# The inputs of a recurrence: 128x32 matmuls by step, or 128x128 matmuls over pairs of slots

**Profile.** The page is one execution under the profiler, slowest core; times in us unless marked ns, Lnnn a source line. Parts: engine busy times, 40 slices in busy tenths (PEclk is TensorE's granted clock), DMA queues, the critical chain, the costliest instruction groups (busy, mean ns, idle before and its releaser), DMA issues.

```text
span 4066.0 us, 177778 instructions
## 1 busy us (share of the span) xinstructions
PE 3938.3 (97%) x64922; PEld 3194.4 (79%) x64922; DVE 2471.7 (61%) x10709; ACT 1441.1 (35%) x5316; POOL 1364.2 (34%) x3105
## 2 busy tenths in 40 slices
PE   5799999999999999999999999999999969999998
PEld 4578888888888888888888888888888856666665
DVE  7677777777777777777777777777777721111111
ACT  7533333333333333333333333333333312222222
POOL 5324444444444444444444444444444420000000
PEclk8899999999999999999999999999999969999999
DMA  4200000000000000000000000000000001111111
GB/s 155 55 7 11 11 10 11 10 10 11 10 11 10 10 11 10 11 10 10 15 11 11 10 10 11 10 11 10 10 11 10 7 24 41 46 41 46 41 46 52
DMA packets 218878, 87.89 MB, mean 22 GB/s; under 512 B 139953, under 2 KB 205905, under 8 KB 218705
## 3 DMA queue, kind: packets, MB, share of 16 engines
q1 hardware_dynamic: 215168, 83.91, 8.0%
q10 hardware_dynamic: 3664, 3.37, 0.3%
HBM read 53.70 MB, written 33.55 MB: 21 GB/s over the span
## 4 chain that ended last, share of the span: by engine, by line
PE 93%; DVE 3%; issue 2%; POOL 1%; ACT 1%; ACTq 0%; DVEq 0%; POOLq 0%
PE bank L829 25%; PE bank L887 12%; PE bank L817 11%; PE bank L880 8%; PE bank L955 7%; PE bank L968 7%; PE bank L848 7%; PE bank L951 4%; PE bank L859 3%; PE bank L922 3%; PE bank L868 2%; PE bank L907 1%; PE bank L853 1%; DVE STX L560 1%; PE bank L929 1%
## 5 line engine op out<-in xcount | busy, mean ns | idle before, releaser
L829 PE MATMUL bank<-WHH,H 128*32 128x128 f32 x32768 | 1107.7, 276 | 8.7 <-DVE H L622 8.6
L829 PEld LDWEIGHTS bank<-WHH,H 128*32 128x32 f32 x32768 | 832.8, 109 | 216.1 <-issue 93.0
L817 PE MATMUL bank<-WIH,INP 128*32 128x128 f32 x16384 | 635.5, 273 | 1.5 <-DVE INP L657 1.5
L487 ACT ACTIVATE HTOK<-bank 128x128 f32<-128x128 f32 x1024 | 279.3, 273 | 788.6 <-PE bank L829 777.2
L646 DVE SCALAR_TENSOR_TENSOR ACC<-bank,GR,ACC 128x128 f32<-128x128 f32 x1792 | 549.2, 343 | 2.0 <-ACT ACC L494 1.4
L968 PEld LDWEIGHTS bank<-Y,VT 128*128 128x128 f32 x2048 | 315.1, 191 | 249.9 <-ACT Y L539 249.9
L817 PEld LDWEIGHTS bank<-WIH,INP 128*32 128x32 f32 x16384 | 468.8, 110 | 1.8 <-DVE INP L657 1.8
L955 PE MATMUL bank<-INP 128*128 128x384 bf16 (+1 forms) x1546 | 459.9, 354 | 0.5 <-DVE ACC L741 0.5
L745 DVE TENSOR_SCALAR bank<-INP,SH 128x512 f32<-128x512 f32 x66 | 49.7, 754 | 621.8 <-ACT Y L539 620.6
L968 PE MATMUL bank<-Y,VT 128*128 128x32 f32 x2048 | 412.3, 284 | 0.9 <-ACT Y L539 0.9
L539 ACT ACTIVATE Y<-bank 128x32 f32<-128x32 f32 x1024 | 201.8, 197 | 521.0 <-PE bank L968 521.0
(11 more groups left out here) (143 smaller groups left out, 7289.3 us busy)
## 6 DMA issues: line engine op xcount, KB each, us to landing
CI<-in_x SPq DMA_DIRECT2D x64, 256.0 KB, 2.8
XR<-in_x SPq DMA_DIRECT2D x32, 512.0 KB, 5.3
lt_rows<-LC SPq DMA_DIRECT2D x256, 64.0 KB, 1.6
XR<-lt_rows SPq DMA_DIRECT2D x32, 512.0 KB, 3.2
out<-X SPq DMA_DIRECT2D x8, 2048.0 KB, 8.7
WHH<-in_w_hhT ACTq DMA_DIRECT2D x1, 1024.0 KB
X<-in_conv_w ACTq DMA_DIRECT2D x1, 576.0 KB
WIH<-in_w_ihT ACTq DMA_DIRECT2D x1, 512.0 KB
```

Of the source, the lines that this page charges most:

```text
L487: nc.scalar.activation(HTOK[:, :], bPRE[t % 2][:, 0:128], ACT.Tanh).then_inc(tanh_done, 1)
L817: mm(pre[B * j:B * j + B, 0:128].rearrange("p (k i) -> p k i", k=KH), INP[:, par, k, t * B:(t + 1) * B], of_group(WIH[:, k, :], j), start= ...
L829: last = mm(bPRE[t % 2][B * j:B * j + B, 0:128].rearrange("p (k i) -> p k i", k=KH), H[:, ph, k, pt, :], of_group(WHH[:, k, :], j), start= ...
```

**Starting point.**

| quantity | value |
|---|---|
| time, median of 3 runs | 4070.49 us |
| profiled execution: its own time, its span | 4067.71 us, 4066.0 us |
| TensorE matmuls (PE) busy | 3938.3 us, 97% |
| TensorE weight loads (PEld) busy | 3194.4 us, 79% |
| VectorE (DVE) busy | 2471.7 us, 61% |
| ScalarE (ACT) busy | 1441.1 us, 35% |
| GpSimd (POOL) busy | 1364.2 us, 34% |
| share of PE in the chain of work that ended last | 93% |
| of it the recurrent matmuls (L829), the input matmuls (L817) | 25%, 11% |
| mean granted TensorE clock | 0.985 |

**Task.**

```python
seq = jnp.transpose(xn, (0, 2, 3, 1)).reshape(B, H * W, C)            # B=32, H*W=1024, C=128
inp = tanhshrink(jnp.einsum('blc,ic->bli', seq, w_in) + b_in)          # 256 wide
xgate = jnp.einsum('bli,hi->blh', inp, w_ih) + b_ih + b_hh             # 512 wide
def step(h, xg):
    h_new = jnp.tanh(xg + h @ w_hh.T)
    return (h_new, h_new)
```

**Patch.** The inputs of two slots (256 tokens) are now made with the weights as the stationary side: 4 output blocks of 128 by 2 halves of the contraction, 256 columns each, into two PSUM banks. ScalarE adds the bias (a column for each partition) while it writes them to SBUF in an order of step, block, image. VectorE transposes 512 columns of that into a PSUM bank for each slot, and the recurrent matmuls add to it. The matmuls of z and of the last projection, tanhshrink, the gather and the spill also go over 256 tokens once in two slots; the bias copies of ScalarE are gone. The convolution lies wholly in one slot of a pair and the input matmuls in the other; all six expert matmuls stand behind the fourth step. The recurrence lags by one more slot, the last stage by two.

```diff
-LAG = dict(z=0, rnn=1, moe=2, put=3, conv=PER_ROW + 3, ln=PER_ROW + 5, wx=PER_ROW + 6)
+LAG = dict(z=0, rnn=2, moe=3, put=4, conv=PER_ROW + 4, ln=PER_ROW + 6, wx=PER_ROW + 8)
...
 # ScalarE
-                        act.wait_ge(tanh_done, STEPS * g + t + 1)
-                        bias(t)
+                def gates_in(from_bank, j0, ready):
+                    for j in (j0, j0 + 1):
+                        last = nc.scalar.activation(
+                            XGS[:, :, j, :], from_bank[:, 2 * TOK * (j - j0):2 * TOK * (j - j0 + 1)].rearrange(
+                                "p (t b) -> p t b", b=B), ACT.Identity, bias=BG[:, j:j + 1])
+                    last.then_inc(ready, 1)
...
                 step(1)
+                if "z" in on and s == 1:
+                    act.wait_ge(xga_ps, (i >> 1) + 1)
+                    act.wait_ge(pre_set, i - 1)
+                    gates_in(bZ, 0, xga_sb)
                 step(2)
+                if "z" in on and s == 1:
+                    act.wait_ge(xgb_ps, (i >> 1) + 1)
+                    gates_in(bC, 2, xgb_sb)
...
 # VectorE
+                def inputs_of_slot(par):
+                    nc.vector.transpose(bPRE[par][:, :], XGS[:, STEPS * par:STEPS * (par + 1), :, :].rearrange(
+                        "p t j b -> p (t j b)")).then_inc(pre_set, 1)
...
                 state(0)
+                if "rnn" in on and s == 0:
+                    inputs_of_slot(1)
...
                 state(3)
+                if "z" in on and s == 1:
+                    dve.wait_ge(xgb_sb, (i >> 1) + 1)
+                    inputs_of_slot(0)
...
 # TensorE
-                    for k in range(KI):
-                        for j in range(KH):
-                            mm(pre[B * j:B * j + B, 0:128].rearrange("p (k i) -> p k i", k=KH),
-                               INP[:, par, k, t * B:(t + 1) * B],
-                               of_group(WIH[:, k, :], j), start=False, stop=False, skip_group_check=True)
+                def gates_in(to, j0, j):
+                    for k in range(KI):
+                        last = mm(to[:, 2 * TOK * (j - j0):2 * TOK * (j - j0 + 1)], WIH[:, k, 128 * j:128 * j + 128],
+                                  INP[:, k, :], start=(k == 0), stop=(k == KI - 1))
+                    return last
...
                     if "rnn" in on:
-                        if not (isinstance(i, int) and i == 1 and t == 0):
+                        if t == 0:
+                            pe.wait_ge(pre_set, g + 1)
+                        if not (isinstance(i, int) and i == LAG["rnn"] and t == 0):
                             pe.wait_ge(h_sb, STEPS * g + t)
...
-                    if t < STEPS - 1 and "rnn" in on:
-                        inputs(t + 1, 1 - s)
-                    if t == STEPS - 1 and "z" in on:
-                        pe.wait_ge(inp_ready, i + 1)
-                        inputs(0, s)
...
+                if "z" in on and s == 1:
+                    pe.wait_ge(inp_ready, (i >> 1) + 1)
...
+                    for j in (0, 1):
+                        last = gates_in(bZ, 0, j)
+                    last.then_inc(xga_ps, 1)
                 step(2)
...
+                    gates_in(bC, 2, 2)
...
+                if "z" in on and s == 1:
+                    gates_in(bC, 2, 3).then_inc(xgb_ps, 1)
+                if "conv" in on and s == 0:
+                    taps(split + 5, 3 * TAPS).then_inc(conv_ps, 1)
+                step(3)
+                if "moe" in on:
...
+                    for p in range(6):
+                        last = expert_part(p)
+                    last.then_inc(moe_ps, 1)
```

More of the change, by code:

```diff
@@ L85, in metaformer @@
         G0, B0, G1, B1 = (sb(n, [128, 1]) for n in ("G0", "B0", "G1", "B1"))
-        BG = sb("BG", [128, 128])
+        BG, BG2 = (sb(n, [128, KH]) for n in ("BG", "BG2"))
         IDRW = sb("IDRW", [128, 128 + NE])
@@ L100, in metaformer @@
         XIN = sb("XIN", [128, 2, TOK])
-        TH = sb("TH", [128, KI, TOK])
-        INP = sb("INP", [128, 2, KI, TOK])
+        INP = sb("INP", [128, KI, 2 * TOK])
+        XGS = sb("XGS", [128, 2 * STEPS, KH, B])
         HTOK = sb("HTOK", [128, 128])
@@ L111, in metaformer @@
         T3C = sb("T3C", [128, 2 * TOK])
-        LC = sb("LC", [128, TOK])
+        LC = sb("LC", [128, 2 * TOK])
         CCH, CCL = (sb(n, [128, 2 * IMGS, WW + 2 * PAD], F32R) for n in ("CCH", "CCL"))
@@ L160, in metaformer @@
         eb_zero, quad_ready = sem("eb_zero"), sem("quad_ready")
-        bias_ready, pre_open = sem("bias_ready"), sem("pre_open")
+        pre_open, pre_set = sem("pre_open"), sem("pre_set")
+        xga_ps, xgb_ps, xga_sb, xgb_sb = (sem(n) for n in ("xga_ps", "xgb_ps", "xga_sb", "xgb_sb"))
         bias_in = sem("bias_in")
@@ L184, in metaformer @@
         WARM, WARM_PIECE = (512, 384), (384,)
-        ZEROF = INP[:, :, :, :].rearrange("p a k n -> p (a k n)")
-        ZERO = INP[:, 0, :, :].rearrange("p k n -> p (k n)").bitcast(BF16)
+        ZEROF = INP[:, :, :].rearrange("p k n -> p (k n)")
+        ZERO = INP[:, 0, :].bitcast(BF16)
         HALF = WW // 2
@@ L198, in metaformer @@
                    (RB[:, :], router_b.partition_broadcast(128))]
-        for m in range(KH):
-            weights += [(dst[32 * m:32 * m + 32, :].rearrange("p (k i) -> p k i", k=KH),
-                         of_group(src, m)[0].partition_broadcast(32)) for dst, src in ((BG, b_ih), (BG2, b_hh))]
+        col_weights = [(dst[:, :], src.rearrange("o (j p) -> p (o j)", j=KH)) for dst, src in ((BG, b_ih), (BG2, b_hh))]
         late_weights = [(EB4[32 * q:32 * q + NE, :], expert_b) for q in range(4)]
-        W_LD = 16 * (len(weights) + len(late_weights))
+        W_LD = 16 * (len(weights) + len(late_weights) + len(col_weights))
         sp_waits, pool_waits, dve_waits = sem("sp_waits"), sem("pool_waits"), sem("dve_waits")
@@ L273, in row @@
             def row(r, between=None):
[L275 to L279, removed]
+                for u in range(PER_ROW // 2):
+                    wait_first(sp, lc_sb, PER_ROW * r + 2 * u + 2, sp_waits)
+                    sp.dma_start(lt_rows[bass.ds(some_row(r), 1), :, 2 * u * TOK:2 * (u + 1) * TOK
+                                         ].rearrange("r c n -> (r c) n"), LC[:, :]).then_inc(spilled, 16)
+                    if u == 3 and between:
                         between()
@@ L305, in _ @@
             row(HH - 1)
-            wait_first(sp, spilled, 16 * GROUPS, sp_waits)
+            wait_first(sp, spilled, 8 * GROUPS, sp_waits)
             def four_rows(q, loads):
@@ L376, in _, with gather @@
             rstd(R0, V0, MV0, EPS_BN, r0_ready)
[L378 to L382, removed]
+            def gather(p):
+                nc.gpsimd.tensor_copy(XIN[:, :, :].rearrange("p a (s b) -> p (a s) b", s=STEPS),
+                                      X[:, :, bass.ds((p & (GROUPS // 2 - 1)) * 2 * STEPS, 2 * STEPS)
+                                        ].rearrange("p b s -> p s b")).then_inc(xin_ready, 1)
             pool.wait_ge(norm_done, 64)
-            gather(0, 0)
+            gather(0)
             pool.wait_ge(ys_zero, 1)
@@ L407, in slot @@
                                             ).then_inc(cc_ready, 1)
-                if "z" in nxt:
-                    wait_first(pool, z_ps, i, pool_waits)
-                    gather(i + 1, 1 - s)
+                if "z" in nxt and s == 1:
+                    wait_first(pool, z_ps, (i >> 1) + 1, pool_waits)
+                    gather((i >> 1) + 1)
                 if "moe" in on:
@@ L441, in _ @@
             pool.wait_ge(x3_ready, GROUPS // 2)
-            nc.gpsimd.memset(INP[:, :, :, :], 0.0).then_inc(zero_ready, 1)
+            nc.gpsimd.memset(INP[:, :, :], 0.0).then_inc(zero_ready, 1)
             nc.gpsimd.memset(YS[:, WW - 1, :], 0.0).then_inc(y2, 1)
@@ L451, in _ @@
                 act.dma_start(dst, src).then_inc(w_ld, 16)
+            for dst, src in col_weights:
+                act.dma_start(dst, src, allow_slow_non_contiguous=True).then_inc(w_ld, 16)
             act.wait_ge(eb_zero, 1)
@@ L471, in _ @@
             act.wait_ge(bias_in, 1)
[L472 to L478, removed]
-                bias(t)
             def slot(i, s, on, nxt):
-                g, o, n, q, l = i - 1, i - LAG["moe"], i - LAG["put"], i - LAG["conv"], i - LAG["ln"]
+                g, o, n, q, l = i - LAG["rnn"], i - LAG["moe"], i - LAG["put"], i - LAG["conv"], i - LAG["ln"]
                 def step(t):
@@ L486, in step @@
                         act.wait_ge(pre_ready, STEPS * g + t + 1)
-                        nc.scalar.activation(HTOK[:, :], bPRE[t % 2][:, 0:128], ACT.Tanh).then_inc(tanh_done, 1)
-                        act.wait_ge(tanh_done, STEPS * g + t + 1)
-                        bias(t)
+                        nc.scalar.activation(HTOK[:, :], bPRE[s][:, 128 * t:128 * t + 128], ACT.Tanh
+                                             ).then_inc(tanh_done, 1)
+                def gates_in(from_bank, j0, ready):
```

(95 more changed lines are left out.)

8 lines of the change are left out of this document (1 added, 7 removed).

**Predicted.** TensorE was taken to bound the pipeline of slots. A pair 0.2 us longer over some 128 pairs gave 26 us, two more slots of lag a few; the forecast was 4095 us, range 4010 to 4175.

**Outcome.** Run time went up by 2.2%.

The changed kernel took 4157.8 us (median of 4 runs, 4154.19 to 4158.42) beside 4069.88 us before: 88 us slower, ratio 1.0216 with a 95% interval of 1.0198 to 1.0234. The clock does not explain it: the mean granted TensorE clock is 0.983 (0.985 before), and 1.00 in every stretch of the pipeline that was looked at in either trace.

The account below looks back on a forecast made before the run.

Parts of the forecast that it names:

- TensorE bounds the pipeline, and the exchange of narrow for wide matmuls is about even: Pipeline of slots: TensorE is the bound; 3.7 us of narrow input matmuls a pair give way to 3.4 to 3.9 us.
- TensorE waits 0.17 us for the state at the border: Slot border before the change: TensorE was said to wait 0.17 us for the state in a slot of 11.92 us.
- At the slot border WOUT waits for ScalarE's LC copy, since nothing fills that time any more: Behind a slot's first step: without 0.46 us of input matmuls ahead of WOUT, TensorE waits for the copy freeing its bank.
- In every second slot the first step also awaits a 0.7 us transpose: First step of every second slot: awaits VectorE's 512-column transpose, estimated 0.7 us, on top of the state's 0.31 us.
- I put the pair at 0.2 us longer: over some 128 pairs 26 us: Sum over a pair of slots: 0.92 us lost at borders, 3.4 added against 2.8 removed elsewhere, put at 0.2 us longer.
- Two more slots of lag add a few: Whole pipeline: two more slots of lag were said to add a few us beside the 26 us of the pairs.
- The way to the other side: Slot border: transpose hides behind six expert matmuls, 0.17 us waits vanish; pair about 0.5 us shorter, 4010 us; faster 0.33.

**Why the prediction was wrong.**

It forecast a slower kernel and named the right place, and it was wrong about the size: 25 us were forecast (4095 us from 4070), 88 were measured (4157.8), though the range of 4010 to 4175 us held the time. The main cause of the loss is a wait at the slot border: the output projection of the recurrence (WOUT) now waits for a ScalarE copy that frees its PSUM bank, worth 52 of the 88 us. The step that failed is the sum over a pair of slots: it was put at 0.2 us longer and is 0.58 us longer. Below, the odd slot of a pair is the one with the wide input matmuls, the even one that with the convolution.

- **TensorE bounds the pipeline, and the exchange of narrow for wide matmuls is about even.** The second half held: 3.7 us of narrow loads in a pair of slots gave way to 3.8 us for the wide ones, the waits of 0.33 us for the narrow loads behind them included. The first half was too simple. TensorE had work for all of the steady stretch, but the next limit was close: with all narrow input matmuls left out of the kernel before, it took 3893.5 us, 1.4 us a pair less and not 3.7. The chain of router norm, softmax, tanh and state transpose came right behind (the weight loads then waited 0.83 us for the state in each first step), and so did VectorE's norm behind the convolution (waits of up to 0.52 us in the third). A removed block therefore buys less than its length, while the wide blocks stand in steps where the state is ready some 0.8 us before TensorE is; that they cost their whole length there was not tried.
- **TensorE waits 0.17 us for the state at the border.** A misreading. In the changed kernel, at the border into the odd slot, the state is transposed at 2010.24 us and the last weight load ends at 2010.77, and the narrow loads still start 0.17 us later, at 2010.94. The 0.17 us stand between wide and narrow loads whether the state is there or not. The sum of the forecast does not use them; its way to a faster kernel, in which they vanish, does.
- **At the slot border WOUT waits for ScalarE's LC copy, since nothing fills that time any more.** Right, and it is the main cause of the measured outcome: WOUT's loads stand still for 0.54 us in the odd slot (0.20 us before) and for 0.27 us in the even one. With WOUT written to an idle bank, so that it needs no copy, and nothing else moved but the waits for the two banks, the changed kernel took 4105.7 us: 52 of the 88 us, and 0.40 us of a pair.
- **In every second slot the first step also awaits a 0.7 us transpose.** Right: it took 0.68 us, and the loads stood still for 0.39 us, 0.17 us of them as before. Cutting it to 128 columns (the inputs of three of the four steps left out), with WOUT moved, took 35 us off the kernel (4131.8 to 4096.4 us), and 0.24 us off a pair.
- **"I put the pair at 0.2 us longer: over some 128 pairs 26 us".** This is the step that failed. The pair is 0.58 us longer. The prediction's own terms said so: 0.92 us lost again at the borders, 3.4 us added against 2.8 us removed elsewhere, less 0.1 us for the joined z and last projection, make 0.5 us; why it then says 0.2 it does not tell. Two terms were also off, one each way: the wide blocks were put at 3.4 us, the low end of its own 3.4 to 3.9, and take 3.8 with the two waits of 0.33 us for narrow loads behind them; the borders take back 0.40 + 0.24 = 0.64 us, not 0.92. With these, 3.8 - 3.7 - 0.1 + 0.64 make about 0.6 us (the 0.1 us was not measured).
- **"Two more slots of lag add a few".** Also too small, and not in the 4095 (4070 and 26 are 4096 already): the first recurrent step starts 11.2 us later and the stretch after the last one is 4.8 us longer, 16 us in all. The second of these is less certain: in four kernels whose last part is that of the kernel before, the stretch took 818 to 823 us.
- **The way to the other side, the transpose hidden behind the six expert matmuls,** did not come about: the weight loads of the experts and of three transposes end at 2022.53 us, the 512-column transpose at 2022.79.

Put together, 52 us for the copy, 35 us for the transpose and 16 us at the two ends are 103 us, more than the 88 measured. In the steady stretch the same two waits are 0.64 us of a pair, and the pair is 0.58 us longer: without them the remaining exchange would be even to within 0.06 us, as forecast. The waits were not taken away together, and the transpose was shortened, not hidden; that much stays argued. Not tried either: the changed kernel with the experts in their former places, and with part of the wide matmuls left out.

**What to carry to other kernels.**

Work on a busy engine that stands between two waits is partly filler: before taking it away, look at what the engine would wait for last at that spot (here a PSUM copy on ScalarE and a chain of small VectorE and GpSimd operations), and expect the gap down to it, not the length of the work. When matmuls of 32 columns already run side by side on the column groups, the full-array form costs about the same (here 3.8 us in place of 3.7); what it changes is where in the order the work stands and who must finish before whom. When an experiment moves a wait, check the next trace for what the moved wait now holds up: here it hid half of the gain.

**What the runs showed of the hardware.**

At each change between narrow (128x32) and wide (128x128) weights the weight loads stood still: 0.20 us before a wide load behind a recurrent step, and in the other direction 0.33 us behind the wide fp32 matmuls of 256 columns, 0.37 us behind the experts' matmuls of 512 columns, and 0.12 to 0.17 us behind the others, the slot's last transposes among them (0.17). The change kept eight such borders each way in a pair and put wide fp32 matmuls of 256 columns ahead of three of them. It also took away the two behind the experts, of which this row of the kernel before is one:

```profile
1999.54 0.81 PEld L829 LDWEIGHTS bank<-WHH,H 128*32 128x32 f32 x32 [0.37 <-issue]
```

From 1500 to 2500 us the waits before the narrow loads add up to 1.60 us of a pair before and 1.95 us after the change; 0.22 us of the difference are the wait for the 512-column transpose, so the new waits behind wide matmuls cost 0.12 us of a pair on balance, a small part of the 0.58. The Trainium skill, page "TensorEngine Tiling (Array Packing)", section "Tiling Modes", says that changing the tiling mode drains TensorE; the trace agrees, with these 0.12 to 0.37 us.

The narrow form was no waste: sixteen narrow instructions of 128 columns took 0.46 us and eight full ones of 128 columns 0.97 us, 0.029 against 0.121 us each, a ratio of 4.2. Counted from the first load of a block to the first of the next, 32 narrow ones took 0.80 us and the eight full ones 0.89 us, a ratio of 4.4. The same page's section "Theoretical Speedup" puts the gain at up to four times where the small dimension is at most 32; the trace is at that figure, a little above by either way of counting.

VectorE's transpose of 512 fp32 columns from SBUF into PSUM took 684 ns, one of 128 columns 285 ns (in the kernel with the shortened transpose), and the state's, 128 columns from SBUF to SBUF, 310 ns: means of 1500 to 2500 us.
